# The C factor of a state-space stage: part of the read-outs on GpSimd, and C spread by transfers

**Trace summary.** How to read it: one execution, slowest core, us unless ns; L and a number is a source line. 1 busy time by engine, 2 the same in 40 slices (tenths; PEclk the granted TensorE clock), 3 DMA queues, 4 the chain that set the end, 5 groups by cost and what they waited for, 6 DMA issues and landing times. The chain is left out here.

```text
span 3164.7 us, 33536 instructions
## 1 busy us (share of the span) xinstructions
PE 2481.2 (78%) x9976; PEld 1178.2 (37%) x9976; DVE 1904.0 (60%) x3089; ACT 1250.9 (40%) x2028; POOL 1385.0 (44%) x795
## 2 busy tenths in 40 slices
PE   5888889898459999956778677686877445999994
PEld 3334344333225555532223222222322123555552
DVE  3777788777243322220789888898988964322224
ACT  1354445555232222222565565555646323222220
POOL 2112222211225555521576665756667622555552
PEclk7899999999669999978889899899988765999997
DMA  4422233330162111122130422314033016311114
GB/s 87 61 40 41 42 50 41 54 48 8 55 241 107 44 44 44 44 89 68 47 104 17 110 59 62 83 43 110 23 82 77 24 60 236 116 44 44 44 44 176
DMA packets 139892, 222.39 MB, mean 70 GB/s; under 512 B 19940, under 2 KB 102756, under 8 KB 135620
## 3 DMA queue, kind: packets, MB, share of 16 engines
q1 hardware_dynamic: 119816, 178.58, 22.1%
q0 software_dynamic: 13632, 37.24, 3.8%
q10 hardware_dynamic: 6272, 4.46, 0.4%
HBM read 117.20 MB, written 44.04 MB: 51 GB/s over the span
## 5 line engine op out<-in xcount | busy, mean ns | idle before, releaser
L1078 DVE TENSOR_TENSOR_SCAN mamba_state<-mamba_decay,mamba_drive 128x512 f32<-128x512 f32 x512 | 596.6, 1206 | 188.6 <-PEq L63 90.3
L926 POOL TENSOR_TENSOR mamba_drive<-mamba_dtx,mamba_b_bc 128x2048 f32<-128x2048 f32 x128 | 579.3, 4530 | 257.9 <-DVE mamba_state L1078 239.9
L1744 PE MATMUL moe_h<-moe_w_all,moe_xs_t 128*128 x1136 | 539.2, 597 | 12.2 <-SPq L1650 12.2
L1005 ACT ACTIVATE mamba_decay<-mamba_dt,mamba_a_neg 128x512 f32<-128x512 f32 x512 | 350.3, 689 | 387.5 <-DVE mamba_state L1078 387.1
L456 DVE TENSOR_REDUCE att_negmax<-att_ring 128x1 f32<-128x512 f32 x512 | 347.8, 687 | 130.5 <-PE att_ring L584 117.5
L404 ACT ACTIVATE att_probs<-att_st 128x512 f32<-128x512 f32 x512 | 289.0, 598 | 235.8 <-PE att_st L609 132.6
L1158 PE MATMUL mamba_ya<-mamba_state,mamba_fold 128*64 128x512 f32 x1024 | 290.9, 698 | 98.1 <-DVE mamba_state L1085 91.6
L1674 POOL TENSOR_TENSOR moe_hid<-moe_up,moe_sil 128x512 f32<-128x512 f32 x142 | 179.0, 1261 | 344.0 <-issue 315.4
L1085 DVE TENSOR_TENSOR mamba_state<-mamba_state,mamba_cb 128x1024 f32<-128x1024 f32 x256 | 304.5, 1194 | 2.8 <-PE mamba_cb L1151 2.7
L1761 PE MATMUL moe_opx<-moe_w_all,moe_hid_t 128*128 x1136 | 282.2, 391 | 2.2 <-ACT moe_hid_t L1694 2.2
L609 PE MATMUL att_st<-att_q,att_k 98*128 98x512 bf16 x512 | 207.9, 410 | 71.7 <-ACT att_probs L404 38.5
(11 more groups left out here) (251 smaller groups left out, 3333.1 us busy)
## 6 DMA issues: line engine op xcount, KB each, us to landing
moe_w_all<-in_w_all SPq DMA_DIRECT2D x16, 1536.0 KB, 14.3
mamba_dt<-mamba_padded SPq DMA_DIRECT2D x32, 512.0 KB, 7.0
mamba_dtx<-mamba_expert_rows SPq DMA_DIRECT2D x32, 512.0 KB, 8.6
mamba_b_bc<-b_rows SPq DMA_DIRECT2D x128, 128.0 KB, 2.9
att_q<-att_part SPq DMA_DIRECT2D x96, 128.0 KB, 4.3
att_k<-att_part SPq DMA_DIRECT2D x96, 128.0 KB, 4.8
moe_b_all<-in_b_all SPq DMA_DIRECT2D x16, 640.0 KB, 15.3
moe_x_rows<-x_rows SPq DMA_DIRECT2D x8, 1024.0 KB, 9.4
```

Source lines behind the costliest of these rows:

```text
L926: nc.gpsimd.tensor_tensor(drive[:, m % 2, :, :], unit_of(source["dtx2"], m), over_blocks(b_bc[:, p % 2, :]), ALU.mult).then_inc(t["drive_r ...
L1005: nc.scalar.activation(decay[:, k % 2, :], source["dt2"][:, m % 2, i, :], ACT.Exp, scale=a_neg[:, m % 2, i, m // 2 % NP:m // 2 % NP + 1]). ...
L1078: nc.vector.tensor_tensor_scan(state[:, n % NSLOT, i, :], decay[:, k % 2, :], drive[:, n % 2, i, :], 0.0, ALU.mult, ALU.add).then_inc(t["s ...
L1744: last = nc.tensor.matmul(out[:, i % 2, :], xs_t[:, i % 2, c, :], w_all[:, bass.ds(e * WE + at + c * HID, HID)], start=(c == 0), stop=(c = ...
```

**Old kernel.**

| | before |
|---|---|
| time, median of 3 (us) | 3160.64 (3157.23 to 3161.75) |
| the profiled execution: its time / its span (us) | 3166.48 / 3164.7 |
| first start to last start of the scans (us from the span's start) | 1515.9 to 2568.5 |
| busy over the whole span: VectorE, GpSimd, ScalarE, TensorE (us) | 1904.0, 1385.0, 1250.9, 2481.2 |

**Reference program.**

```python
x_dbl = x_b @ w_xproj
B_mat, C_mat = jnp.split(x_dbl, 2, axis=-1)
dt = jax.nn.softplus(x_b @ w_dt + b_dt)

def step(h, ins):
    dt_t, B_t, C_t, x_t = ins
    A_bar = jnp.exp(dt_t[:, :, None] * A[None])
    B_bar = dt_t[:, :, None] * B_t[:, None, :]
    h = A_bar * h + B_bar * x_t[:, :, None]
    y_t = jnp.einsum('bdn,bn->bd', h, C_t)
    return (h, y_t)
...
y = jnp.transpose(y, (1, 0, 2)) + D * x_b
y = y * _silu(z)
return y @ w_out + residual
```

**Change tried.** C and B are both stored to DRAM for each row (in float32, no split into three parts, and no work of GpSimd for it). Transfers spread C of each pair over the partitions into an SBUF buffer with two slots. GpSimd multiplies ten of the 32 half read-outs of a row by C from that buffer; VectorE does the other 22 by C from the PSUM bank as before, where TensorE now copies C with a float32 matmul by the identity. The transfers of the phase are in another order, and so are the matmuls, ScalarE's takings of the projections and three of its longer activations. The cut diff:

```diff
-        pick = sb("pick", [96, NP, P], BF16)
...
-                 "bc": sb(f"bc{k}", [96, S], BF16), "b_d": b_rows_d[k]} for k in range(2)]
-        b_bc = sb("b_bc", [P, 2, S], F32)
+                 "bc_d": bc_rows_d[k]} for k in range(2)]
+        b_bc, c_bc = sb("b_bc", [P, 2, S], F32), sb("c_bc", [P, 2, S], F32)
...
+            by_pool = {(0, 0), (1, 0), (1, 1), (3, 0), (3, 1), (4, 0), (6, 0), (8, 0), (12, 0), (13, 1)}
...
+            def reads_to(engine, units, halves=(0, 1), sems=("read_ready", "pool_read")):
+
+                dve_order = [(n, h) for n in range(U) for h in range(2) if (n, h) not in by_pool]
+                pool_order = [(n, h) for n in range(U) for h in range(2) if (n, h) in by_pool]
+                for sem, done in (("read_ready", dve_order), ("pool_read", pool_order)):
+                    count = max([done.index((n, h)) + 1 for n in units for h in halves if (n, h) in done], default=0)
+                    if count and sem in sems:
+                        engine.wait_ge(t[sem], count)
+
+            def c_needed(p):
+
+                return 16 * 2 * ((p + 1) // 2 if p % 2 else p // 2)
...
+                    def load_c(p):
+                        source = cur if p < NP else other
+                        if core and p > 1:
+                            sp.wait_ge(t["c_done"], p - 1)
+                            reads_to(sp, range(2 * p - 2), sems=("pool_read",))
+                        for k in range(2):
+                            sp.dma_start(c_bc[k * HS:k * HS + HS, p % 2, :], source["bc_d"][NS + 2 * (p % NP) + k].partition_broadcast(HS)
+                                         ).then_inc(c_loaded[p % 2], 16)
...
-                        for p in range(3, NP):
-                            load_b(p)
+                        load_c(1)
+                        load_b(3)
+                        load_c(2)
+                        load_b(4)
+                        load_c(3)
+                        load_c(4)
+                        load_c(5)
+                        load_b(5)
+                        load_b(6)
+                    if prologue:
+                        wait_taken(sp, "X")
+                        sp.dma_start(other["bc_d"], xd[:, :]).then_inc(t["b_stored"], 16)
+                        sp.wait_ge(t["b_stored"], 16)
+                    if core:
+                        load_b(7)
+                        load_c(6)
                     if prologue:
                         spread(other["dt2"], dt, t["dt_ready"], t["dt_loaded"])
+                        spread(other["dtx2"], soft, t["dtx_ready"], t["dtx_loaded"])
+                        load_b(NP)
+                    if core:
+                        load_c(7)
+                    if prologue:
+                        load_b(NP + 1)
                     if epilogue:
-                        sp.wait_ge(t["pp_taken"], turn["O1"] + 1)
+                        wait_taken(sp, "O1")
                         sp.dma_start(token_major(x_out_d[bass.ds(last_row * S, S), :]), out[:, :, :]).then_inc(t["x_stored"], 16)
                     if prologue:
-                        spread(other["dtx2"], soft, t["dtx_ready"], t["dtx_loaded"])
-                        sp.wait_ge(t["pp_taken"], turn["X"] + 1)
-                        sp.dma_start(other["b_d"], xd[0:NS, :]).then_inc(t["b_stored"], 16)
-                        sp.wait_ge(t["b_stored"], 16)
-                        load_b(NP)
-                        load_b(NP + 1)
+                        load_c(NP)
                         sp.wait_ge(t["dt_loaded"], 64)
                         sp.wait_ge(t["dtx_loaded"], 64)
                         for k in range(2):
                             sp.wait_ge(b_loaded[k], 32 * (NP // 2 if core else 1))
+                        sp.wait_ge(c_loaded[0], c_needed(NP) if core else 32)
...
-                    def split_b_c(i):
-                        high = other["bc"]
-                        if i == 0:
-                            pool.wait_ge(t["pp_taken"], turn["X"] + 1)
-                            if epilogue:
-                                pool.wait_ge(t["x_stored"], 16)
-                            link(nc.gpsimd.tensor_copy(high[:, :], xd[:, :]))
-                            link(nc.gpsimd.tensor_tensor(xd_res[:, :], xd[:, :], high[:, :], ALU.subtract))
-                        else:
-                            if has_unit(14):
-                                pool.wait_ge(t["drive_ready"], drives_to(14))
-                            link(nc.gpsimd.tensor_copy(high[32:64, :], xd_res[32:64, :]))
-                            link(nc.gpsimd.tensor_copy(high[64:96, :], xd_res[64:96, :]))
-                            link(nc.gpsimd.tensor_tensor(high[64:96, :], xd_res[64:96, :], high[64:96, :], ALU.subtract))
+                    def read_out(n, half):
+
+                        if n + 2 >= U and not prologue:
+                            pool.wait_ge(t["scan_done"], IC * (n + 1))
+                        if n > 1:
+                            pool.wait_ge(c_loaded[n // 2 % 2], c_needed(n // 2))
+                        blocks = slice(2 * half, 2 * half + 2)
+                        nc.gpsimd.tensor_tensor(state[:, n % NSLOT, blocks, :], state[:, n % NSLOT, blocks, :],
+                                                c_bc[:, n // 2 % 2, :].rearrange("p (a s) -> p a s", a=1).broadcast_to([P, 2, S]), ALU.mult).then_inc(t["pool_read"], 1)
...
+                        if core:
+                            for half in range(2):
+                                if (m - 2, half) in by_pool:
+                                    read_out(m - 2, half)
...
-                        if prologue and m in (13, 14):
-                            split_b_c(m - 13)
...
-                    takes = {4: "T0", 5: "T1", 7: "I0", 11: "I1", 13: "I2", 15: "C0", 17: "C1", 21: "C2", 22: "I3", 25: "C3",
-                             29: "D0", 32: "D1", 35: "D2", 41: "D3", 49: "X", 57: "Z0", 60: "Z1", 63: "Z2", 64: "Z3"}
+                    takes = {4: ("T0",), 5: ("T1",), 7: ("I0",), 11: ("I1",), 13: ("C0",), 15: ("I2",), 19: ("C1",), 22: ("C2",), 24:
+                             ("I3",), 25: ("C3",), 29: ("D0",), 33: ("D1",), 37: ("D2",), 41: ("D3",), 45: ("X",), 55: ("Z0",), 58:
+                             ("Z1",), 63: ("Z2",), 65: ("Z3",)}
...
+                        if prologue and k == 43:
                             exp_soft()
                         if prologue and k == 44:
                             ln_soft()
-                        if core and k == 47:
+                        if core and k == 63:
                             gate_activation()
-                        if ahead and k == 59:
+                        if ahead and k == 57:
                             normalise()
-                        if ahead and k == 63:
+                        if ahead and k == 61:
...
-                        if core:
+                        if core and (n, half) not in by_pool:
                             read_out(n, half)
-                        if epilogue and s in (19, 20):
-                            add_residual(s - 19)
+                        if epilogue and s in (21, 23):
+                            add_residual((21, 23).index(s))
...
-                    def spread_c(p):
+                    def copy_c(p):
+
                         if p:
-                            pe.wait_ge(t["read_ready"], 4 * p)
-                        nc.tensor.matmul(cb[:, :], pick[:, p, :], cur["bc"][:, :], start=True, stop=True).then_inc(t["c_done"], 1)
+                            pe.wait_ge(c_loaded[p % 2], c_needed(p))
+                            reads_to(pe, range(2 * p), sems=("read_ready",))
+                        nc.tensor.matmul(cb[:, :], ident[:, :], c_bc[:, p % 2, :], start=True, stop=True).then_inc(t["c_done"], 1)
 
                     def add_half(p, half, end_group=False):
                         if not end_group:
-                            pe.wait_ge(t["read_ready"], 4 * p + 3 + half)
+                            reads_to(pe, (2 * p, 2 * p + 1), (half,))
```

More of the change, by code:

```diff
@@ L769, in mamba_stage @@
         weights_loaded = ctx.enter_context(nc.semaphore("weights_loaded", num=FIRST_SEMAPHORE + 2 * SOFTWARE))
-        weight_loads = [(w_in[:, :, :], w["w_in"].rearrange("(c p) n -> p c n", p=P)), (pick[:, :, :], w["pick"]), (fold2[:, :], w["fold2"]),
-                 (w_x[:, :, :], w["w_xproj3"].rearrange("(c p) n -> p c n", p=P)),
+        weight_loads = [(w_in[:, :, :], w["w_in"].rearrange("(c p) n -> p c n", p=P)), (fold2[:, :], w["fold2"]),
+                 (w_x[:, :, :], w["w_xproj"].rearrange("(c p) n -> p c n", p=P)),
                  (w_dt[:, :, :], w["w_dt"].rearrange("(c p) n -> p c n", p=P)),
@@ L828, in phase, with taken_by_dve, wait_taken @@
             ahead, epilogue = ahead_row is not None, last_row is not None
-            uses = ["T0", "T1", "I0", "I1", "I2", "C0", "C1", "C2", "I3", "C3", "D0", "D1", "D2", "D3"] if prologue else []
```

(66 more changed lines are left out.)

50 lines of the change are left out of this document (19 added, 31 removed).

**Estimate beforehand.** VectorE was taken to set the pace in the state-space stage. Per row -11.9 - 5 + 4 + 1.5 + 1 = -10.4 us, over eight rows -83 us: 3160.6 to 3078 us, range 3048 to 3118 us.

**Outcome.** The edit cost 1.3% of the run time.

| | before | changed |
|---|---|---|
| time, median (us) | 3160.15 (3157.23 to 3161.75) | 3201.41 (3199.20 to 3203.21) |
| the profiled execution: its time / its span (us) | 3166.48 / 3164.7 | 3199.85 / 3197.8 |

The ratio is 1.0134, with a 95% interval of 1.0117 to 1.0151: the change makes the kernel 41 us slower.

The account below looks back on a forecast made before the run.

Parts of the forecast that it names:

- Ten read-outs leave VectorE, -11.9 us per row: State-space stage: ten read-outs of 1.19 us each were to leave VectorE, saving 11.9 us per row.
- The 5 us stall at the split of C goes: VectorE's 5.13 us stand before its scans, from GpSimd's late split of C and drive, was to vanish: 5 us per row.
- GpSimd's product takes about 2.2 us: Ten added 128x1024 products on GpSimd at about 2.2 us each: 22 us, taking GpSimd to about 101 us per row.
- falls to about 106: VectorE's busy time per row in the state-space stage was to fall from 118.1 to about 106 us.
- 4 us per row of waits for drives: Where GpSimd makes both halves, its 8.9 us cycle exceeds 4.8 us of scans, so VectorE waits: 4 us per row charged.
- 1.5 us per row for ScalarE: With fewer read-outs between scans, ScalarE's other work shows more often as waits for a decay: 1.5 us per row charged.
- Up to 1 us for the tail: The gate activation moved near the row's end was to lengthen its tail by up to 1 us.
- The way named to the other side: Drives, C loads and read-outs lock into a GpSimd-bound chain; 18 us of new waits per row give 3170 us; slower 0.04.

**Why the prediction was wrong.**

Forecast: 3078 us, -83 us. Measured: 3201.4 us, +41 us. The main cause of the slowdown is a pair that acts together in each of the six rows that prepare another row's layernorm. First, some VectorE instructions whose operands all lie in SBUF don't run while GpSimd computes, and the change puts GpSimd to work just where they stand: 30 us of them became 82 us, more than half of the 95 us that the moved read-outs saved. Second, two things wait in order behind something slow: GpSimd's read-outs and next drive behind a layernorm root (a wait of 6.9 us for the drive, 2.3 us before), and ScalarE's decays behind a normalisation that waits for transfers (VectorE waits 6.2 to 7.7 us for them). Three variants show it, each held against the kernel before with the same work. Turning both orders (GpSimd's ready read-outs ahead of the root, ScalarE's normalisation four decays later) took the difference from +41 to +24 us; leaving out the weighted sums and coefficients that are blocked took it to +14 us; both together took it to -59 us (3076.1 against 3135.5 us). The second of the two loses without the first: with all 32 read-outs of a row left on VectorE, in the changed order and with the new transfers, the sums took 20 us as before, but the scans waited 101 us for decays instead of 34 us, and the kernel was 50 us slower than the kernel before.

Step by step:

- "Ten read-outs leave VectorE, -11.9 us per row": right. 95.3 us less for 80 read-outs, in the trace.
- "The 5 us stall at the split of C goes": right that it goes, it is in no row of the changed kernel. But it was charged in eight rows, and the trace before has it in six: 31 us and not 40.
- "GpSimd's product takes about 2.2 us": nearly, it takes 2.35 us. GpSimd has 826 us of work in the 1090 us stage, and the kernel with the same load on GpSimd, both orders turned and the blocked instructions left out was the fastest of all; the load didn't decide.
- VectorE "falls to about 106" us of busy time per row: this step failed. It took each other VectorE instruction at its old length, and VectorE's busy time fell by 38 us in the stage instead of 95. The trace before already held the sign: a coefficient of 4 numbers per partition with a mean of 1.06 us beside others of 0.15 us; in the row looked at it lasted until a drive ended (1985.81 and 1985.78 us). In the kernel before, both groups of weighted sums began just as a drive ended (0.3 us of overlap), which is luck; with GpSimd's queue shifted by read-outs the first group met a whole drive of 4.7 us and the second the last 1.4 us of one. Cost: 52 us in the trace; in time 28 us with the order as it is (from +41 to +14 us), and 79 to 83 us with the orders turned (from +24 to -59 us), which includes what else hangs on these instructions, as the variance that GpSimd waits for.
- "4 us per row of waits for drives": wrong in place, and near in size by luck. The forecast looked for units where GpSimd's cycle exceeds VectorE's; what happened is that GpSimd stood idle for 8.06 us in front of a wait on VectorE, with ready read-outs behind it. The wait grew from 2.3 to 6.9 us, 4.6 us per row in six rows, 28 us against the 32 us charged.
- "1.5 us per row for ScalarE": the step that failed by most among the waits. Decay waits went from 34.4 to 88.9 us in the stage, +6.8 us per row; 41 of the 88.9 us stand behind the normalisation. The forecast priced ScalarE's work and not its in-order waits: the diff moves the normalisation from behind decay 59 to behind 57 and issues the transfers that it waits for in another order. It then stood 7.2 to 8.7 us for them in all six rows, where before it had stood 2.4 us in one. With the normalisation later alone the decay waits were 38.5 us.
- "Up to 1 us for the tail": near. The gate product's waits for TensorE went from 16.9 to 23.2 us in the stage, and the wait at a row's end from 2.2 to 2.4 us before to 2.8 to 3.0 us in most rows.
- The way named to the other side, waits locked to GpSimd and the transfer queue, is right in part: the waits sit behind GpSimd's and ScalarE's order and the transfer queue, but the chain isn't bound by GpSimd's load. Its 3170 us was short, since it left the blocked instructions out.

Why the losses hide each other: the blocked sums and the root fall on the same stretch, between GpSimd's third and fifth drive of a row. With the read-outs moved ahead of the root VectorE waited 4.6 us less per row for the drive, but the sums, now beside running read-outs, took 25 us more, 4.2 us per row, so that the scans behind the drive started only 0.3 us earlier, counted from the first sums (31.1 against 31.4 us). The 11 us that were left came further on in the row: in the one looked at, a decay wait of 3.9 us became 2.9 us. So a repair tried alone looks poor: both orders turned were worth 18 us alone and the blocked instructions left out 28 us alone, and the two together 101 us. The 25 us of longer sums are the part of this that the traces show; the rest isn't taken apart.

What stays open: how much of the order's cost is the last C transfer of a row (a wait of 2.3 to 5.2 us for the copy of C in the runs with the later normalisation), how much TensorE's new order and how much its float32 copy. The kernel with no read-outs on GpSimd was 50 us slower than the kernel before; its trace doesn't part these, as its order is built for another split. No run took the new order without the transfers of C. No run took the later normalisation without the sums either, so the gain of 73 us that the two orders bring there (from +14 to -59 us) isn't split between them.

**What to carry to other kernels.**

Before work goes to GpSimd, list VectorE's instructions with all their operands in SBUF, look when they run, and compare the mean of each with its shortest: in this kernel sums with two SBUF inputs and a scalar operation on 4 elements were held for as long as a GpSimd instruction lasted, and no wait showed it. Statistics with one SBUF input were not held, and operands in PSUM kept the scans and read-outs free of it. On an engine that works in order, put what is ready ahead of any wait for another engine or a transfer; and where an in-order wait and a blocked instruction share a stretch, repair both before judging either.

**What the runs showed of the hardware.**

- A VectorE operation on 128x4 elements in SBUF took 0.15 us with GpSimd idle, and 2.15 and 2.38 us while a GpSimd product ran, ending within 0.02 us of its end. In the run with the read-outs moved ahead of the root, the weighted sums took 1.69 us on average, and 0.48 us in the run with no read-outs on GpSimd. GpSimd paid little: its drive beside the blocked sums took 4.71 us instead of 4.51 us.
- Statistics of 128x256 elements in SBUF (one input) took 0.40 to 0.43 us beside GpSimd's drives, as with GpSimd idle.
- VectorE scans (decay in PSUM) and products with one factor in PSUM stayed at 1.2 us beside GpSimd's work in every run.
